# Perceiver stage: context loaded a batch ahead, norms first on VectorE, context normalised on GpSimd

## The diff under test

Context rows of sentence t+1 are loaded in step t, where those of sentence t were (the input has one sentence of zeros more at its end, for the last step of the loop). The normalised context `cn` is written by GpSimd, with a semaphore of its own. On VectorE the scaling of queries and keys and the maximum come first in a step, the statistics after them, and the normalising of x near the end; the sum of squares comes ahead of the choice of the expert. On TensorE the projections of queries and context come ahead of the transposes of z and the routing; on ScalarE and GpSimd the squares and the root move in the same way.

```diff
--- before.py
+++ after.py
@@ -1325,6 +1325,7 @@
             sem("rsum_ready"), sem("prob_ready"), sem("pt_ready"), sem("pt_copied"))
         pv_ready, att_t_copied, o_ready, x_ready = (
             sem("pv_ready"), sem("att_t_copied"), sem("o_ready"), sem("x_ready"))
+        cn_ready = sem("cn_ready")
         rstd_ready, bn_root, bn_steps, one_set = sem("rstd_ready"), sem("bn_root"), sem("bn_steps"), sem("one_set")
         z_ready, zt_ready, zt_copied = sem("z_ready"), sem("zt_ready"), sem("zt_copied")
         z_scaled_ready, z_bn_ready, logits_ready = sem("z_scaled_ready"), sem("z_bn_ready"), sem("logits_ready")
@@ -1342,9 +1343,9 @@
             sp.dma_start(mask_u8[:], k.mask.rearrange("(a n) s -> a (n s)", a=1)).then_inc(mask_loaded, 16)
 
             def work(st):
-                if st.has(0) and (not isinstance(st.pair, int) or st.pair > 0):
-                    n, s = st.n(0), st.slot(0)
-                    sp.wait_ge(xn_ready, n - 1)
+                if not isinstance(st.pair, int) or 1 <= st.step < N:
+                    n, s = st.n(-1), st.slot(-1)
+                    sp.wait_ge(cn_ready, n - 1)
                     sp.dma_start(token[:, s, :], k.ctx_tok[bass.ds(n, 1)].rearrange("a s c -> (a s) c")).then_inc(
                         token_loaded[s], 16)
                 if st.has(8):
@@ -1402,6 +1403,17 @@
                     else:
                         nc.gpsimd.tensor_tensor(rstd[:, at], rstd[:, at], k.const("power")[:, 0:at.stop - at.start],
                                                 ALU.pow).then_inc(rstd_ready, 1)
+                if st.has(0):
+                    n, s = st.n(0), st.slot(0)
+                    after(pool, in_ready, n)
+                    hold(pool, rstd_ready, st.step + 1)
+                    nc.gpsimd.tensor_scalar(cn[:], token[:, s, :], mv[:, 2, 0:1], rstd[:, 2:3], ALU.subtract,
+                                            ALU.mult).then_inc(cn_ready, 1)
+                if st.has(1):
+                    n = st.n(1)
+
+                    pool.wait_ge(ss_ready, n + 1)
+                    nc.gpsimd.tensor_tensor(norm[:], norm[:], k.const("root"), ALU.pow).then_inc(norm_steps, 1)
                 if st.has(7):
                     n = st.n(7)
 
@@ -1409,11 +1421,6 @@
                     hold(pool, choice_ready, n + 1)
                     nc.gpsimd.tensor_scalar(expert_i[:, st.slot(7):st.slot(7) + 1], choice_of[:], -1.0, float(E), ALU.mult,
                                             ALU.add).then_inc(expert_ready, 1)
-                if st.has(1):
-                    n = st.n(1)
-
-                    pool.wait_ge(ss_ready, n + 1)
-                    nc.gpsimd.tensor_tensor(norm[:], norm[:], k.const("root"), ALU.pow).then_inc(norm_steps, 1)
 
             pipeline(pool, N, 7, work)
 
@@ -1479,13 +1486,12 @@
                     after(act, ss_ready, n)
                     square_of(0, p_q)
                     square_of(1, p_l)
+                    act.wait_ge(proj_ready, 3 * n + 3)
+                    square_of(2, p_c)
                 if st.has(6):
                     act.wait_ge(zt_ready, st.n(6) + 1)
                     act.nop(nofuse=True)
                     z_turned(0)
-                if st.has(1):
-                    act.wait_ge(proj_ready, 3 * st.n(1) + 3)
-                    square_of(2, p_c)
                 if st.has(8):
                     n, s = st.n(8), st.slot(8)
                     if st.starts(8):
@@ -1536,25 +1542,6 @@
                     link.then(nc.vector.tensor_tensor(bn_shift[:], bn_gain[:], col("bnm"), ALU.mult))
                     link.then(nc.vector.tensor_tensor(bn_shift[:], col("bnb"), bn_shift[:], ALU.subtract))
                     link.then(nc.vector.tensor_scalar(bn_gain[:], bn_gain[:], 1.0 / S, None, ALU.mult))
-                if st.has(5):
-                    hold(dve, x_ready, st.n(5) + 1)
-                    t = nc.vector.bn_stats(stats[:, 1, :], row(k.x, st.n(5)))
-                if st.has(0):
-                    n, s = st.n(0), st.slot(0)
-                    nc.vector.bn_stats(stats[:, 0, :], row(k.x, n))
-                    dve.wait_ge(token_loaded[s], 16 * (st.use(0) + 1))
-                    t = nc.vector.bn_stats(stats[:, 2, :], token[:, s, :])
-                if st.has(0) or st.has(5):
-                    t.then_inc(ln, 1)
-                    if st.has(0):
-                        after(dve, xn_ready, st.n(0))
-                    if st.has(5):
-                        after(dve, z_ready, st.n(5))
-                    hold(dve, ln, st.step + 1)
-                    for i, there in enumerate((st.has(0), st.has(5), st.has(0))):
-                        if there:
-                            t = nc.vector.bn_aggr(mv[:, i, :], stats[:, i, :])
-                    t.then_inc(mv_ready, 1)
                 if st.has(2):
                     n = st.n(2)
                     dve.wait_ge(norm_steps, n + 1)
@@ -1578,19 +1565,26 @@
                                             ALU.max).then_inc(max_ready, 1)
                     dve.wait_ge(max_ready, n + 1)
                     nc.vector.tensor_scalar(smax[:], smax[:], -XD ** -0.5, None, ALU.mult).then_inc(less_ready, 1)
-                if st.has(0) or st.has(5):
-                    dve.wait_ge(rstd_ready, st.step + 1)
+                if st.has(5):
+                    hold(dve, x_ready, st.n(5) + 1)
+                    t = nc.vector.bn_stats(stats[:, 1, :], row(k.x, st.n(5)))
                 if st.has(0):
                     n, s = st.n(0), st.slot(0)
-                    after(dve, in_ready, n)
-                    nc.vector.tensor_scalar(xn[:], row(k.x, n), mv[:, 0, 0:1], rstd[:, 0:1], ALU.subtract, ALU.mult)
-                    nc.vector.tensor_scalar(cn[:], token[:, s, :], mv[:, 2, 0:1], rstd[:, 2:3], ALU.subtract,
-                                            ALU.mult).then_inc(xn_ready, 1)
-                if st.has(5):
-                    n, s = st.n(5), st.slot(5)
-                    after(dve, zt_ready, n - 1)
-                    nc.vector.tensor_scalar(z[:, s, :], row(k.x, n), mv[:, 1, 0:1], rstd[:, 1:2], ALU.subtract,
-                                            ALU.mult).then_inc(z_ready, 1)
+                    nc.vector.bn_stats(stats[:, 0, :], row(k.x, n))
+                    dve.wait_ge(token_loaded[s], 16 * (st.use(0) + 1))
+                    t = nc.vector.bn_stats(stats[:, 2, :], token[:, s, :])
+                if st.has(0) or st.has(5):
+                    t.then_inc(ln, 1)
+                    if st.has(0):
+                        after(dve, xn_ready, st.n(0))
+                        after(dve, cn_ready, st.n(0))
+                    if st.has(5):
+                        after(dve, z_ready, st.n(5))
+                    hold(dve, ln, st.step + 1)
+                    for i, there in enumerate((st.has(0), st.has(5), st.has(0))):
+                        if there:
+                            t = nc.vector.bn_aggr(mv[:, i, :], stats[:, i, :])
+                    t.then_inc(mv_ready, 1)
                 if st.has(8):
                     n, s = st.n(8), st.slot(8)
                     dve.wait_ge(total_ready, n + 1)
@@ -1604,6 +1598,10 @@
                 if st.has(3):
                     normalised(0)
                     normalised(1)
+                if st.has(1):
+                    n = st.n(1)
+                    dve.wait_ge(sq_ready, 3 * n + 3)
+                    nc.vector.tensor_reduce(norm[:], square[:], AX.X, ALU.add).then_inc(ss_ready, 1)
                 if st.has(7):
                     n = st.n(7)
                     dve.wait_ge(logits_ready, n + 1)
@@ -1618,10 +1616,18 @@
                     dve.wait_ge(score_ready, n + 1)
                     after(dve, expert_ready, n)
                     nc.vector.tensor_reduce(choice_of[:], score[:], AX.X, ALU.max).then_inc(choice_ready, 1)
-                if st.has(1):
-                    n = st.n(1)
-                    dve.wait_ge(sq_ready, 3 * n + 3)
-                    nc.vector.tensor_reduce(norm[:], square[:], AX.X, ALU.add).then_inc(ss_ready, 1)
+                if st.has(0) or st.has(5):
+                    dve.wait_ge(rstd_ready, st.step + 1)
+                if st.has(0):
+                    n, s = st.n(0), st.slot(0)
+                    after(dve, in_ready, n)
+                    nc.vector.tensor_scalar(xn[:], row(k.x, n), mv[:, 0, 0:1], rstd[:, 0:1], ALU.subtract,
+                                            ALU.mult).then_inc(xn_ready, 1)
+                if st.has(5):
+                    n, s = st.n(5), st.slot(5)
+                    after(dve, zt_ready, n - 1)
+                    nc.vector.tensor_scalar(z[:, s, :], row(k.x, n), mv[:, 1, 0:1], rstd[:, 1:2], ALU.subtract,
+                                            ALU.mult).then_inc(z_ready, 1)
                 if st.has(4):
                     n = st.n(4)
                     dve.wait_ge(o_ready, n + 1)
@@ -1676,6 +1682,7 @@
                 if st.has(1):
```

(19 more changed lines are left out.)

## The program it belongs to

```python
def _L1_xattn_ref(x, latents, mask, ...):    # x is the context, latents the sentences
    xn = layernorm(x, ln_x_g, ln_x_b)
    ln = layernorm(latents, ln_l_g, ln_l_b)
    q = ln @ Wq.T
    kv = jnp.concatenate([xn @ Wkv.T, ln @ Wlkv.T], axis=1)
    k, v = (kv[..., :INNER], kv[..., INNER:])
    ...
    qn = rmsnorm(q, qn_g) * SCALE
    kn = rmsnorm(k, kn_g)
    attn = jnp.einsum('bhid,bhjd->bhij', qn, kn)
    attn = jnp.where(full_mask[:, None, None, :], attn, -jnp.finfo(attn.dtype).max)
    attn = jax.nn.softmax(attn, axis=-1)
    out = jnp.einsum('bhij,bhjd->bhid', attn, v)
    ...
    return out @ Wo.T + bo

def _L1_ffn_ref(x, ...):
    z = (x - mu) * jax.lax.rsqrt(var + EPS) * ln_g + ln_b
    z_sent = jnp.mean(z, axis=1)
    z_bn = (z_sent - bn_mean) * jax.lax.rsqrt(bn_var + EPS) * bn_g + bn_b
    probs = jax.nn.softmax(z_bn @ Wr + br, axis=-1)
    idx = jnp.argmax(probs, axis=-1)
    gate = jnp.take_along_axis(probs, idx[:, None], axis=1)[:, 0]
    h = jax.nn.relu(jnp.einsum('bsd,bdh->bsh', z, W_down[idx]) + b_down[idx][:, None, :])
    y = jnp.einsum('bsh,bhd->bsd', h, W_up[idx]) + b_up[idx][:, None, :]
    return y * gate[:, None, None]
```

## Where the time went without the edit

| | |
|---|---|
| median of 3 runs | 1075.27 us (1067.93 to 1079.34) |
| the profiled execution | 1069.83 us, its span 1068.2 us |
| TensorE matmul busy | 882.3 us, 83% |
| VectorE busy | 558.2 us, 52% |
| ScalarE busy | 393.4 us, 37% |
| GpSimd busy | 246.0 us, 23% |
| mean granted clock of TensorE | 0.912 |

### Its profile

The page is one execution under the profiler, slowest core; times in us unless marked ns, Lnnn a source line. Parts: engine busy times, 40 slices in busy tenths (PEclk is TensorE's granted clock), DMA queues, the critical chain, the costliest instruction groups (busy, mean ns, idle before and its releaser), DMA issues. The chain is left out here.

```text
span 1068.2 us, 22862 instructions
## 1 busy us (share of the span) xinstructions
PE 882.3 (83%) x7703; PEld 656.9 (62%) x7704; DVE 558.2 (52%) x1421; ACT 393.4 (37%) x1108; POOL 246.0 (23%) x406
## 2 busy tenths in 40 slices
PE   4888847999998708999995799999955998778875
PEld 1444415777776708999995577777733565445553
DVE  2999963555553613343341545545424675655652
ACT  1444422444443401212120234334323676555651
POOL 1666631000000450000001211111013242232221
PEclk9999966999999558999998899999987999898986
DMA  4893012000000021111122200000000000000000
GB/s 166 281 400 137 20 31 83 13 9 11 7 7 2 2 79 40 35 34 34 34 74 68 92 12 11 15 10 5 1 15 8 8 5 18 10 18 9 14 16 25
DMA packets 37728, 49.68 MB, mean 47 GB/s; under 512 B 4836, under 2 KB 32260, under 8 KB 37544
## 3 DMA queue, kind: packets, MB, share of 16 engines
q1 hardware_dynamic: 34168, 39.98, 11.0%
q0 software_dynamic: 2640, 7.21, 2.0%
q10 hardware_dynamic: 864, 1.76, 0.5%
HBM read 36.59 MB, written 12.34 MB: 46 GB/s over the span
## 5 line engine op out<-in xcount | busy, mean ns | idle before, releaser
L763 DVE TENSOR_REDUCE a_smax<-a_p_s 128x4 f32<-128x512 f32 x128 | 81.9, 682 | 53.6 <-PE a_p_s L874 53.6
L771 DVE TENSOR_SCALAR a_q_t<-a_p_q,constants,a_q_bias 128x128 f32<-128x128 f32 x128 | 43.7, 403 | 100.9 <-PE a_p_q L828 100.9
L701 ACT ACTIVATE a_prob<-a_p_s 128x512 f32<-128x512 f32 x128 | 66.1, 602 | 68.8 <-PE a_p_s L937 68.8
L1266 PEld LDWEIGHTS e_p_h<-e_xs_t,e_w_now 128*128 128x128 f32 x736 | 88.3, 197 | 2.0 <-issue 0.9
L1266 PE MATMUL e_p_h<-e_xs_t,e_w_now 128*128 128x128 f32 x736 | 88.5, 280 | 0.5 <-ACT e_xs_t L1183 0.5
L1252 PE MATMUL e_p_y<-w,e_hidden_t 128*128 x368 | 83.2, 379 | 0.0
L1252 PEld LDWEIGHTS e_p_y<-w,e_hidden_t 128*128 128x128 f32 x368 | 68.1, 190 | 8.6
L170 POOL TENSOR_SCALAR a_rstd<-a_mv 128x1 f32<-128x1 f32 x32 | 6.1, 191 | 273.4 <-DVE a_mv L786 273.4
L1188 ACT ACTIVATE e_hidden_t<-e_p_h,e_b_now 128x128 f32<-128x128 f32 x92 | 26.3, 368 | 112.3 <-PE e_p_h L1266 112.3
L1204 DVE TENSOR_SCALAR e_hidden_t<-e_p_h,e_b_now 128x128 f32<-128x128 f32 x92 | 25.9, 343 | 74.3 <-PE e_p_h L1266 74.3
L525 PE MATMUL l_p_q<-l_wq,l_xn_t 128*128 128x512 f32 x128 | 61.9, 607 | 0.0
(11 more groups left out here) (260 smaller groups left out, 2021.9 us busy)
## 6 DMA issues: line engine op xcount, KB each, us to landing
w<-in_w_w SPq DMA_DIRECT2D x16, 1024.0 KB, 12.3
tokens_by_expert<-l_zero SPq DMA_DIRECT2D x23, 128.0 KB, 3.9
e_xs<-tokens_by_expert SPq DMA_DIRECT2D x23, 128.0 KB, 2.0
experts_output<-e_y POOLq DMA_DIRECT2D x23, 128.0 KB, 2.0
x<-in_x_seq SPq DMA_DIRECT2D x4, 512.0 KB, 5.6
x_by_sequence<-x SPq DMA_DIRECT2D x16, 128.0 KB, 1.7
x<-x_by_sequence SPq DMA_DIRECT2D x4, 512.0 KB, 6.2
out<-p_result SPq DMA_DIRECT2D x16, 128.0 KB, 1.7
```

The costliest lines, as they stand in the source:

```text
L701: nc.scalar.activation(prob[:, i, :], p_s[i][:], ACT.Exp).then_inc(exp_ready, 1)
L763: nc.vector.tensor_reduce(smax[:, i, 0:4], halves(p_s[i][:]), AX.X, ALU.max).then_inc(max_ready, 1)
L771: t = nc.vector.tensor_scalar(q_t[:, half, parity], p_q[:, half * P:(half + 1) * P], k.const("parity")[:, parity:parity + 1], q_bias[:, ha ...
L1266: t = nc.tensor.matmul(o, w1_now[:, s, i, j * P:(j + 1) * P], xs_t[:, i, :], start=i == 0, stop=i == KD - 1)
```

## A guess before measuring

TensorE sets the pace mid-stage, pausing once a step for VectorE's scaled queries and keys. Savings of 22.6 + 3 + 6 + 3 = 35 us from 1075 gave about 1040 us, range 1026 to 1056.

## On the chip

The edit saved 3.6% of the run time.

| | before | after |
|---|---|---|
| median of 4 runs | 1072.47 us (1067.93 to 1079.34) | 1034.42 us (1029.00 to 1038.58) |
| ratio | | 0.9637, 95% interval 0.9564 to 0.9710 |
| the profiled execution, its span | 1069.83 us, 1068.2 us | 1038.58 us, 1036.9 us |
| start of VectorE's last operation ahead of the stage | 785.18 us | 788.75 us |
| start of VectorE's first result | 889.82 us | 891.80 us |

The starts of VectorE's sixteen results divide the stage. They account for the 31.3 us between the two spans: 28.9 us won in the seven steps in which a context load had stood behind a store, 4.3 us won after them, and 2.0 us lost before the first result. Of that loss 3.6 us had arisen before the stage, in code that the change does not touch (VectorE's last operation ahead of it starts at 785.18 us before and at 788.75 us after); the stage up to its first result is itself 1.6 us shorter.

The account below looks back on a forecast made before the run.

Parts of the forecast that it names:

- The pause: Seven steps with the context load behind a store: TensorE's wait for queries and keys shrinks to about 0.2 us, winning 22.6 us.
- The clock: Projection behind the long gap sometimes runs at a lower granted clock; without the gap, 3 us come back.
- The feared way to slower: TensorE without pauses gets the lower clock throughout the seven steps; kernel near 1100 us; slower by over 1%: chance 0.04.
- The steps before: Five steps ahead of the seven: TensorE's gap of only 0.59 us goes too, giving 3 us.
- the earlier projection of the context: On TensorE, the context's projection comes earlier, so the norms are finished sooner; no separate size given.
- The last steps: Three last steps: the chosen expert's copy no longer waits for a reciprocal root, for which TensorE idled 1.86 us; 6 us.
- Normalising the context on GpSimd: Adds work the size of a 0.61 us operation once a step, wanted only in the next step, so off the path.

## Afterwards

### Why the prediction held, and which of its terms were off

The prediction was 1040 us, within 1026 to 1056; measured were 1034.4 us, a ratio of 0.9637 (0.9564 to 0.9710).

**The main cause.** In each of seven steps TensorE stood still for 3.0 to 3.5 us, waiting for queries and keys that VectorE scaled only after the statistics of a context whose transfer, queued on SyncE behind the last store, had just been issued. The change closed that pause, and the seven steps fell from 114.8 to 85.9 us, 28.9 of the 31.3 us between the two traces. Two causes stood in series, the late load and the order on VectorE, and removing either is nearly enough: the load ahead alone brought the seven steps to 90.7 us, the norms first alone to 89.2 us. With both undone and every other part of the change left in, they took 115.9 us and the kernel 1065.2 us. In these steps the order is the stronger half: putting the load alone back into its own step cost nothing (86.0 us, kernel 1034.2 us). Over the whole kernel the norms first alone won less (21.5 us) than the load ahead alone (25.6 us), mostly because the last steps became 4.5 us longer. The last 3.2 us of the seven steps, from 89.2 to 86.0, come from the remaining moves, with the load equally late.

**The pause, predicted 7 x 3.2 = 22.6 us.** Right, but for a slip in the product, which is 22.4. TensorE's pauses for queries and keys in the seven steps add up to 22.5 us before (3.42, 3.09, 3.18, 3.46, 2.96, 3.37, 3.03); after, all of its idle time that the trace lists there is 0.8 us.

**The clock, predicted 3 us.** Too small. TensorE's busy time for the same 526 recorded matmuls fell from 92.3 to 84.7 us, 7.6 us, as the granted clock rose from 0.93 to 1.00. With the load ahead alone, which leaves TensorE's order as it was, it fell by 8.5 us, to 83.8. The place was right: 7.4 of these 8.5 us lie in the projection right behind the pause (20.6 to 13.2 us over the seven steps). The count was wrong: 3 us are about two steps with that projection at the lower clock (1.2 GHz of 2.4), and it was five of the seven in which it took 3.25 to 3.50 us and not 1.88. The feared way to slower, a lower clock for a TensorE without pauses, did not appear. The granted clock over the seven steps was 0.93, 0.93 and 0.91 in the three kernels with pauses of about 3 us, and 1.00 in all those whose pauses were 1.2 us or less. The Trainium skill, in "TensorE: Matmul & The Clock Gate", Part 1, says that the throttled state is the default and activity releases it; these traces agree.

**The steps before, predicted 3 us.** Missed. In the five steps ahead of the seven TensorE waited only some 0.6 us for queries and keys, and the step of the prediction that failed is that this short pause would close too once the norms stood first. It closed in the last of the five only (0.76, 0.68, 0.67 and 0.45 us in the others), because the norms need a square root that takes GpSimd 2.3 us. Before, VectorE filled that time with the statistics, and the root ended only 0.1 us before the norms were taken up; now it idles in it, 1.38 us in one such step. One work in front of another was hiding a wait. Nor were the norms finished sooner there, as had been expected from the earlier projection of the context: in one such step that projection starts 7.3 us ahead of TensorE's next transposes of queries and keys before and 7.4 us after. The stretch with these pauses gave nothing: from the transposes of queries and keys just ahead of it to the first result it took 66.2 us before and 66.3 us after. The stage from its start to the first result did become 1.6 us shorter (104.6 to 103.1 us), but that was won ahead of these steps, where no term had been set down, and some of it may be scatter: with only the load put back in its own step the same part of the stage took 103.7 us, with only the context put back on VectorE 101.4 us.

**The last steps, predicted 6 us.** The mechanism was right for a part, the size too large: 4.3 us. Of the three waits of TensorE for the copy of the chosen expert (1.86, 2.03, 2.25 us) the last two shrank to 0.78 and 1.00 us, and the first stayed, at 2.37 us, since the copy now stands behind the maximum, which waits for TensorE's own scores. Moving that copy alone in the kernel before won 2.5 us there. The other 1.8 us came from moves that no term of the sum counted, and which of them is open.

**Normalising the context on GpSimd, predicted off the path.** Right, though the operation was sized too small: 1.01 us at the median, not the 0.61 us of its neighbour, and 0.37 us on VectorE before. With it back on VectorE the kernel took 1034.2 us, the same.

The terms that missed nearly cancelled: 4.6 us too little for the clock, 0.9 us too much for the pause (21.7 us went), 1.4 us too much up to the first result and 1.7 us too much for the last steps. Inside the stage the traces show 1.6 + 28.9 + 4.3 = 34.8 us won, where the sum said 35; that the two are so near is in part luck. The medians lie further apart than the traces, 38.1 us, and the sum started from a median before of 1075.3 us that a fourth run brought to 1072.5. Both distances are within the runs' own spread (1067.9 to 1079.3 us before, 1029.0 to 1038.6 us after).

### What to carry to other kernels

When an engine in strict order does work that can wait ahead of work that another engine waits for, turn the order round first: it closed the pause even with the transfer still late. Then look at what else the turned engine now waits for: the order alone made the last steps 4.5 us longer. Before counting a small pause as won, ask what the work that stood there was hiding; here a 2.3 us square root took its place. And price a pause of TensorE at more than its length: 22.5 us of pauses of about 3 us cost another 8.5 us in slower matmuls, while pauses of about 1 us (6.8 us in all) left the granted clock at 1.00.

### What the runs showed of the hardware

A short operation of VectorE can be held up by one of GpSimd. The scaling of the norms (128x12) took 0.14 us at the median in the kernel before. In the kernel after it takes 0.42 to 0.56 us in the steps where it starts during GpSimd's addition of the batch shift, and 0.17 us in the earlier steps, where it does not. Two neighbours in the timeline of the kernel after, GpSimd and then VectorE:

```profile
904.33 0.61 POOL L1383 TENSOR_TENSOR p_z_bn<-p_z_scaled,p_bn_shift 128x256 f32<-128x256 f32 x1
```

```profile
904.41 0.56 DVE L1548 TENSOR_SCALAR p_norm<-p_norm 128x12 f32<-128x12 f32 x1
```

They end together, at 904.94 and 904.97 us, and so do the two in all nine such steps, within 0.04 us. The Trainium skill, in "SBUF — State Buffer", section "SBUF: two separate sides", calls the port pair that the two engines share an exclusive lock: of a GpSimd operation and a VectorE operation that needs the pair, whichever starts first holds it for its whole instruction. The trace agrees. It cost little here: in seven of the nine steps TensorE was still busy with its own transposes, and in the other two it waited 0.34 and 0.54 us for the queries and keys.
